# A postnorm attention and mixture-of-experts layer on eight cores: half of the shared down products moved into the last expert, and the gate-weighted rows added by TensorE

**Profiler page.** One profiled execution on the slowest core, in us unless ns is written; L12 is line 12 of the kernel. 1 busy time (PEld: TensorE's weight loads), 2 busy tenths in 40 slices (PEclk: granted clock), 3 DMA queues, 4 the chain that ended last, 5 costly groups with the idle time before them and its releaser, 6 DMA issues.

```text
span 1710.4 us, 26870 instructions; the slowest of 8 cores (1689.5 to 1710.4 us)
## 1 busy us (share of the span) xinstructions
PE 1535.1 (90%) x11613; PEld 926.1 (54%) x11668; DVE 681.1 (40%) x946; ACT 576.1 (34%) x776; POOL 288.3 (17%) x382
## 2 busy tenths in 40 slices
PE   4999996999999999989999889897799798776895
PEld 1444443666666445434485756666586657554342
DVE  2553664777787655711121211222122212110098
ACT  1111335999999411200012223121232223110212
POOL 3001001000000000121131413333233412110000
PEclk9999998999999999999999989999989999888998
DMA  9989997999999997896999999999999999999855
GB/s 159 173 133 133 125 111 104 139 121 127 141 115 117 130 256 180 224 165 144 163 140 224 188 177 202 210 251 169 199 223 266 171 188 217 226 249 191 225 226 221
DMA packets 66533, 304.55 MB, mean 178 GB/s; under 512 B 26976, under 2 KB 27360, under 8 KB 40800
## 3 DMA queue, kind: packets, MB, share of 16 engines
q0 software_dynamic: 49584, 202.65, 77.1%
q1 hardware_dynamic: 15392, 93.90, 16.0%
q10 hardware_dynamic: 1440, 6.29, 1.1%
HBM read 557.36 MB, written 93.45 MB: 381 GB/s over the span
## 4 chain that ended last, share of the span: by engine, by line
PE 64%; DMA 24%; DVE 6%; issue 2%; ACT 1%; POOL 1%; another core or an unknown queue 1%; DVEq 0%; ACTq 0%; POOLq 0%
DMA gu<-wgu 10%; PE pd L1077 9%; PE Sps L901 7%; PE AOps L930 7%; PE pG L1051 6%; PE pU L1059 6%; PE pQ L857 5%; PE pc L940 5%; PE pG L966 5%; PE pU L976 4%; DMA wd<-wdn_b,spidx 3%; PE pK L814 3%; PE pV L836 3%; DMA Ygt<-y1d,idxall 3%; DMA wd<-wdn_b 2%; DVE fin L1698 2%
## 5 line engine op out<-in xcount | busy, mean ns | idle before, releaser
L1181 ACT ACTIVATE F<-Sps 128x1024 bf16<-128x1024 f32 x288 | 280.2, 1024 | 17.6 <-PE Sps L908 17.6
L1051 PE MATMUL pG<-ygT,gu 128*128 128x0 bf16 x1872 | 197.7, 256 | 62.0 <-DMA gu<-wgu 54.3
L1077 PE MATMUL pd<-wd,hT 128*128 128x0 bf16 x1408 | 228.5, 312 | 23.7 <-DMA wd<-wdn_b 13.8
L1210 ACT ACTIVATE gs<-pG 128x512 bf16<-128x512 f32 x143 | 85.2, 597 | 483.9 <-PE pG L1051 306.7
L1051 PEld LDWEIGHTS pG<-ygT,gu 128*128 128x128 bf16 x1872 | 152.9, 102 | 82.4 <-DMA gu<-wgu 57.8
L1663 DVE TENSOR_TENSOR hT<-gs,pU 128x512 bf16<-128x512 bf16 x88 | 60.5, 687 | 343.7 <-PE pU L1059 323.6
L1059 PE MATMUL pU<-ygT,gu 128*128 128x0 bf16 x1872 | 191.3, 251 | 0.8 <-issue 0.7
L901 PE MATMUL Sps<-QTA,KTA 70*128 70x512 bf16 (+3 forms) x768 | 174.5, 329 | 4.5 <-DMA QTA<-r_all 4.4
L1077 PEld LDWEIGHTS pd<-wd,hT 128*128 128x128 bf16 x1408 | 106.4, 99 | 131.3 <-DMA wd<-wdn_b 14.1
L930 PE MATMUL AOps<-F,VA 128*128 128x512 bf16 (+3 forms) x768 | 172.1, 326 | 0.2 <-ACT F L1181 0.2
L1059 PEld LDWEIGHTS pU<-ygT,gu 128*128 128x128 bf16 x1872 | 154.0, 101 | 24.1 <-issue 1.3
(11 more groups left out here) (206 smaller groups left out, 1644.9 us busy)
## 6 DMA issues: line engine op xcount, KB each, us to landing
gu<-wgu POOLq DMA_DIRECT2D x95, 1024.0 KB
wdn_b<-wdn POOLq DMA_DIRECT2D x32, 1408.0 KB, 52.0
wd<-wdn_b SPq DMA_DIRECT2D x32, 1408.0 KB
wqT<-wqt POOLq DMA_DIRECT2D x8, 1024.0 KB, 16.5
woT<-wot POOLq DMA_DIRECT2D x16, 512.0 KB, 16.9
y1f<-ACC SPq DMA_DIRECT2D x8, 1024.0 KB, 5.7
fin<-y1f SPq DMA_DIRECT2D x8, 1024.0 KB
rload<-pk SPq DMA_DIRECT2D x8, 1024.0 KB, 8.6
```

Source lines behind the costliest of these rows:

```text
L1051: i = e.matmul(pG[v % 2][:].shape_from_register(shape), w[:, 128 * a:128 * (a + 1)], yT[:, CAP * a:CAP * (a + 1)].shape_from_register(shap ...
L1077: i = e.matmul(pd[m % 3][:].shape_from_register(shapes[1 + a]), h[fc][:, 128 * a:128 * (a + 1)], wd[d % RWD][:, 512 * fc:512 * (fc + 1)] . ...
L1181: e.activation(F[G % 4][:], Sps[G % 2][:], AF.Exp).then_inc(s_ae, 1)
L1210: e.activation(gs[v % 2][:], pG[v % 2][:], AF.Silu).then_inc(s_es, 1)
```

**Old kernel.**

| what | value |
|---|---|
| time, median of 3 runs | 1718.31 us (1716.5 to 1866.7) |
| the profiled execution: time, span of its slowest core (core 7) | 1712.2 us, 1710.4 us |
| spans of the other cores | 1689.5 to 1705.0 us |
| busy share of TensorE, VectorE, ScalarE, GpSimd | 90%, 40%, 34%, 17% |
| 1440 to 1480 us: TensorE busy, DMA share, moved | 35.50 us, 1.02, 218 GB/s |
| 1480 to 1520 us | 34.84 us, 1.01, 246 GB/s |
| 1520 to 1560 us | 20.08 us, 1.01, 222 GB/s |
| 1560 to 1590 us | 24.80 us, 1.01, 191 GB/s |
| 1590 to 1620 us | 23.12 us, 0.74, 214 GB/s |
| 1620 to 1650 us: TensorE, VectorE busy, DMA share | 30.00 us, 26.24 us, 0.57 |
| 1650 to 1680 us | 30.00 us, 29.61 us, 0.72 |
| 1680 to 1710 us | 10.72 us, 23.10 us, 0.56 |
| read-back of `hTs`: issued, from issue to landing | 1505.08 us, 88.4 us |
| load of a quarter of the shared down weights (`swd`), issue to landing | 40.1 us |

**Task.**

```python
x = layernorm(x + attention(x))          # 32 heads, 8 KV heads, window 1024
probs = softmax(x @ gate_w.T)            # 8 experts, top 2, gates normalised
h = silu(x @ w_gate[e]) * (x @ w_up[e])
down = h @ w_down[e]                     # D_MODEL 2048, D_FFN 1408
routed = sum over e of gates[t, e] * down[e, t]
shared = silu(x @ sw_gate) * (x @ sw_up) @ sw_down
x = layernorm(x + routed + shared)
```

**Modification.** The copy out of PSUM multiplies each routed row by its gate; the gates travel with the token numbers in the slot table. Sixteen of the 32 shared down products (quarters 0 and 1 of each tile) are made among the last expert's units: eight behind the unit of index 3 and eight behind units 4 to 9. VectorE copies them to SBUF (`fq`) and adds the low half of `y1` to them during the last expert's downs. For the high half, TensorE accumulates both quarters in one PSUM tile and adds the two gate-weighted rows of `pk` by matmuls with the identity; for the low half it makes the sum of the two rows. VectorE then does two additions of 1024 columns for a tile. The last expert's `gu` loads go through four ring buffers, two `swd` quarters are loaded during the expert ahead of it, `htd` has one contiguous row for each partition, and the last expert's first three `wd` quarters are loaded behind `hTs`.

```diff
 RGU, RWD, RYG = 7, 3, 5
-SWD_AT = (5, 7, 8, 9)
+LAST_SLOT = (5, 6, 0, 1, 5, 6, 0, 5, 6, 0, 5)
+LAST_SLOT = (5, 6, 0, 1, 5, 6, 0, 5, 6, 0, 5)
+SD_EARLY = {3: 8, 4: 1, 5: 1, 6: 2, 7: 2, 8: 1, 9: 1}
...
+    fq = [sb(f"fq{i}", at, [128, 1024], F32) for i, at in enumerate(
+        (21504, 62464, 90112, 94208, 100352, 104448, 136192, 206848))]
+    yl = [sb(f"yl{i}", at, [128, 1024], F32) for i, at in enumerate(
+        (10240, 14336, 78848, 82944, 179200, 183296, 10240, 14336))]
+    yh = [sb(f"yh{i}", (162816 if i < 4 else 108544 - 16384) + 4096 * i,
+             [128, 1024], F32) for i in range(NT)]
...
-    psd = pG + pU + pd
+    pF = [psum(f"pF{i}", [128, 1024]) for i in range(4)]
...
     for i, u in enumerate(RING):
-        GU_SLOT[u] = i % RGU
-        GU_PREV[u] = RING[i - RGU] if i >= RGU else None
-        if i >= RGU:
-            GU_NEXT[RING[i - RGU]] = u
+        slot = LAST_SLOT[u[1]] if u[0] == NP - 1 else i % RGU
+        same = [w for w in RING[:i] if GU_SLOT[w] == slot]
+        GU_SLOT[u] = slot
+        GU_PREV[u] = same[-1] if same else None
+        if same:
+            GU_NEXT[same[-1]] = u
...
+        def load_shared_down(e, n):
+            if n == 0:
+                e.wait_ge(s_eu, v_done(NP - 2, 9))
+            r = 128 * (4 * NE + n)
+            e.dma_start(swd[n][:], WDN[r:r + 128, :]
+                        ).then_inc(s_swd[n], 16)
         def gather_next(turned):
             if turned and turned[1] % 2:
                 g = 4 * (turned[0] - 1) + turned[1] // 2 + RYG
...
                 load_after(e, main, c)
                 if spill:
                     load_after(e, spill, c)
-                for n in range(4):
-                    if i + 1 == len(GROUPS) and c == SWD_AT[n]:
-                        e.wait_ge(s_eu, v_done(main, c))
-                        r = 128 * (4 * NE + n)
-                        e.dma_start(swd[n][:], WDN[r:r + 128, :]
-                                    ).then_inc(s_swd[n], 16)
+                if i + 2 == len(GROUPS) and c == 9:
+                    load_shared_down(e, 0)
+                if i + 2 == len(GROUPS) and c == 10:
+                    e.wait_ge(s_eu, v_done(main, c))
+                    load_shared_down(e, 1)
+                if i + 1 == len(GROUPS) and c == 7:
+                    e.wait_ge(s_sd, NT)
+                    load_shared_down(e, 2)
+                if i + 1 == len(GROUPS) and c == 9:
+                    e.wait_ge(s_eu, v_done(main, c))
+                    load_shared_down(e, 3)
...
-            e.dma_start(HTD[fc], hst[fc % 2][:]).then_inc(s_hst[fc % 2], 16)
+            e.dma_start(HTD[:, TC * fc:TC * (fc + 1)], hst[fc % 2][:]).then_inc(s_hst[fc % 2], 16)
         load_down(e, 1, 3)
         for pos in range(2, NP - 1):
             if not spilled(pos):
                 for q in range(4):
                     load_down(e, pos, q)
-        for q in range(3):
-            load_down(e, NP - 1, q)
+        def load_low_half(t):
+            e.dma_start(yl[t][:], Y1F[128 * t:128 * (t + 1), 0:1024]
+                        ).then_inc(s_yl[t // 2], 16)
+        def load_high_half(t):
+            e.dma_start(yh[t][:], Y1F[128 * t:128 * (t + 1), 1024:2048]
+                        ).then_inc(s_yh[t // 4], 16)
         e.wait_ge(s_eu, v_done(NP - 2, NF - 1))
-        for t in range(2):
-            e.dma_start(fin[t][:], Y1F[128 * t:128 * (t + 1), :]
-                        ).then_inc(s_yl[t], 16)
         for a in range(4):
             e.wait_ge(s_so[a], SO0 + 16 * len(SPILLS))
         e.wait_ge(s_gtp, 8 * (NP - 1))
         e.wait_ge(s_hst[0], 16 * 6)
         e.wait_ge(s_hst[1], 16 * 5)
-        e.dma_start(hTs[:].rearrange("p (f c) -> p f c", c=TC),
-                    HTD.rearrange("f p c -> p f c")).then_inc(s_hl, 16)
-        load_down(e, NP - 1, 3)
+        e.dma_start(hTs[:], HTD).then_inc(s_hl, 16)
+        load_down(e, NP - 1, 0)
+        load_down(e, NP - 1, 1)
+        load_down(e, NP - 1, 2)
+        e.wait_ge(s_eu, v_done(NP - 1, 3))
+        n = 4 * ORDER[NP - 2] + 3
+        e.wait_ge(s_wcx[n % 4], 16 * (n // 4 + 1))
+        e.dma_start(wdx[:], WDN_B[128 * n:128 * (n + 1), :]
+                    ).then_inc(s_wdx, 16)
         e.wait_ge(s_eu, v_done(NP - 1, NF - 1))
-        for t in range(2, 4):
-            e.dma_start(fin[t][:], Y1F[128 * t:128 * (t + 1), :]
-                        ).then_inc(s_yl[t], 16)
+        e.wait_ge(s_sd, 2 * NT)
+        for t in range(2):
+            load_low_half(t)
+        for t in range(4):
+            load_high_half(t)
+        for i in (1, 2):
+            e.wait_ge(s_ed, d_done(4 * (NP - 2) + i - 1))
+            for t in (2 * i, 2 * i + 1):
+                load_low_half(t)
+        e.wait_ge(s_ya, 2)
+        for t in range(6, NT):
+            load_low_half(t)
+        for t in range(4, NT):
+            load_high_half(t)
         for a in range(4):
             e.wait_ge(s_sc[a], 16 * NE)
+        e.wait_ge(s_ya, 6)
         for t in range(NT + 3):
             if t < NT:
                 if t >= 3:
-                    e.wait_ge(s_fs, 2 * (t - 2))
+                    e.wait_ge(s_sd, 2 * NT + 2 * (t - 2))
                 e.dma_start(rload[t % 3][:],
                             PK[256 * t:256 * (t + 1), :]
                             .rearrange("(p j) d -> p (j d)", j=2)
                 e.wait_ge(s_fy, u + 1)
                 e.dma_start(Y[128 * u:128 * (u + 1), :], fin[u % 4][:]
                             ).then_inc(s_out[u % 4], 16)
-                if u + 4 < NT:
-                    e.wait_ge(s_out[u % 4], OUT0 + 16)
-                    e.dma_start(fin[u % 4][:],
-                                Y1F[128 * (u + 4):128 * (u + 5), :]
-                                ).then_inc(s_yl[u % 4], 16)
         for i in range(4):
             e.wait_ge(s_out[i], OUT0 + 32)
...
         def down_quarter(pos, q, h, group):
             d = 4 * (pos - 1) + q
-            if spilled(pos):
+            w = wd[d % RWD]
+            if d == 4 * (NP - 1) - 1:
+                w = wdx
+                e.wait_ge(s_wdx, 16)
+            elif spilled(pos):
                 e.wait_ge(s_wdo[d % RWD], WDO0 + wd_loads(d))
             else:
                 e.wait_ge(s_wd[d % RWD], wd_loads(d))
...
+        def shared_down_early(u):
+            q, t = u // NT, u % NT
+            if u == 0:
+                e.wait_ge(s_hl, 16)
+                e.wait_ge(s_ee, 16 * (NI - 1))
+            if t == 0:
+                e.wait_ge(s_swd[q], SWD0 + 16)
+            if u >= 3:
+                e.wait_ge(s_sa, u - 2)
+            for fc in range(NF):
+                i = e.matmul(pd[u % 3][:],
+                             hTs[:, TC * fc + 128 * t:TC * fc + 128 * (t + 1)],
+                             swd[q][:, 512 * fc:512 * (fc + 1)],
+                             start=(fc == 0), stop=(fc == NF - 1))
+            i.then_inc(s_sd, 1)
+        u = 0
         e.wait_ge(s_rd, R_CNT)
         for n, (main, spill) in enumerate(GROUPS):
             late = GROUPS[n - 1][1] if n else None
...
                     down_quarter(late, SPILL_DOWN_AT[fc], hTo, None)
                 if turned_at_unit(n, fc):
                     gathered_transposed(*turned_at_unit(n, fc))
+                if n + 1 == len(GROUPS):
+                    for k in range(SD_EARLY.get(fc, 0)):
+                        shared_down_early(u)
+                        u += 1
+            if n + 1 == len(GROUPS):
+                e.wait_ge(s_sa, u)
             columns(main, [(k, k) for k in range(1, 5)])
             e.wait_ge(s_eh, v_of(main, NF - 1) + 1)
             for q in range(4):
                 down_quarter(main, q, hT, n)
-        e.wait_ge(s_hl, 16)
-        for u in range(4 * NT):
-            t, q = u // 4, u % 4
+        def shared_high_half(t):
             if t == 0:
-                e.wait_ge(s_swd[q], SWD0 + 16)
-            if u >= 7:
-                e.wait_ge(s_sa, u - 6)
-            elif u >= 4:
+                e.wait_ge(s_swd[2], SWD0 + 16)
+                e.wait_ge(s_swd[3], SWD0 + 16)
+            elif t == 2:
                 e.wait_ge(s_ee, 16 * NI)
-            for fc in range(NF):
-                i = e.matmul(psd[u % 7][:],
-                             hTs[:, TC * fc + 128 * t:TC * fc + 128 * (t + 1)],
+            elif t >= 3:
+                e.wait_ge(s_sa, 2 * NT + 2 * (t - 3) + 1)
+            for q in (2, 3):
+                for fc in range(NF):
+                    e.matmul(pF[t % 3][:, 512 * (q - 2):512 * (q - 1)],
+                             hTs[:, TC * fc + 128 * t:
+                                 TC * fc + 128 * (t + 1)],
                              swd[q][:, 512 * fc:512 * (fc + 1)],
-                             start=(fc == 0), stop=(fc == NF - 1))
+                             start=(fc == 0), stop=False,
+                             skip_group_check=True)
+        def routed_rows(t, half, bank):
+            for dd in range(2):
+                lo = 1024 * half + 512 * dd
```

(157 more changed lines are left out.)

**Estimate beforehand.** VectorE was taken to bound the end stage, then TensorE at about 6.5 us a tile. A gain of 32 us there, less downs ending some 12 us later, made 20 us: 1698 us predicted, range 1680 to 1716.

**After the run.** Faster: a run takes 0.71% less time than it did.

The changed kernel takes 1704.75 us (median of 14 runs), the kernel before 1716.9 us in the same sessions: a ratio of 0.9929, with a 95% interval of 0.9908 to 0.9951. That is 12 us of the 20 that were forecast, and inside the forecast range. A ratio here is the time of a kernel over that of the kernel before.

What follows compares the result with a forecast made beforehand.

Steps and rivals of the forecast that it cites:

- the pace of the end stage: Behind the last expert's downs: two products and eight more matmuls cost TensorE about 6.5 us a tile, VectorE some 6 us.
- The gain of the end stage: Behind the last expert's downs: the end stage shrinks from 96 to about 64 us, a gain of 32.
- the delay of the downs: In the last expert: early products and read-back make the downs end some 12 us later, near 1627 us.
- the term of 10 to 13 us for the waiting and the end: In the end stage, besides 52 us for eight tiles: last statistics, scale, store and waiting for the first rows.
- The read-back of the shared hidden rows: Ahead of the early products: in one contiguous piece it should still land 10 to 20 us after the third unit.
- 38 us of early products meet only 31 us of waits: In the last expert: sixteen products take 38 us of TensorE, whose weight waits, in some 8 us pieces, total about 31.

**Why the prediction held, and where its steps were off.**

The main cause of the 0.7%: the work behind the last expert's downs, the end stage, became 20.5 us shorter (96.7 to 76.2 us, means of cores 0 to 5). Before, VectorE set its pace with some 10 us a tile, and TensorE needed 9.5 us a tile for its four shared products. The gated additions went from VectorE to TensorE, half of the products into the last expert, and now TensorE sets a pace of 6.48 us a tile. The trace shows who sets the pace; from these numbers both moves were needed, but neither was tried alone. Against the gain, the last expert became 7.5 us longer (112.5 to 120.0 us): its 11 gate-and-up units, among which the 16 early products lie, took 93.9 us instead of 72.3, and its downs 26.2 us instead of 40.2, because the last down quarter is no longer waited for. What sets the units is for the most part the transfers and not those products: with eight of the products all but removed the units took 94.4 us, with 3.9 MB of loads left out 83.9.

The direction, the pace of the end stage and the time within the range were forecast; three steps were not right. The gain of the end stage was put 11.5 us too high and the delay of the downs 2 us too high; the time lies in the range because the range is 36 us wide, and that the second term came so near is in part luck, as its reason held only in part.

- **The end stage was to shrink from 96 to 64 us; it shrank to 76.** The pace was right: 6.5 us a tile forecast for TensorE, 6.48 measured, and TensorE instead of VectorE sets it. Mis-sized was the term of 10 to 13 us for the waiting and the end: it measured 24 us (76.2 less eight tiles of 6.48). From the end of the last matmul to the end of the kernel passed 14.0 us, in which VectorE finishes the last two tiles, ScalarE scales and the last tile is stored. In front of that the first routed rows were waited for by 6.3 us, and TensorE restarted at the lower clock behind it: on core 1 the granted clock was 0.50 (1.2 GHz) from 1631.4 to 1635 us, after 4.86 us without work, and eight matmuls took 3.59 us that take 1.73 one tile later. Most of that wait comes from 8 MB of `y1` that the changed kernel loads ahead of the rows: with a quarter of it loaded behind the first rows it fell to 2.4 us and the end stage to 71.2 us. Handing one of the last tiles to VectorE earlier gained 1.2 us only. The 96 us before had also been read as VectorE's alone; the first 9.5 us of them were TensorE's first four products.
- **The read-back of the shared hidden rows was to land 10 to 20 us late.** It was waited for 2.7 us. The forecast took its issue at 1505 us and its 88.4 us in flight from the kernel before. There the issue stood on SyncE's queue behind three loads that waited for free buffers. With those behind it, core 1 issued it at 1485.71 us instead of 1491.77, and its flight took 21.8 us instead of 90.3: the flight is the larger part. The change also gave the rows one contiguous piece for each partition; which of the two shortened the flight was not tried apart.
- **The downs were to end 12 us later because 38 us of early products meet only 31 us of waits.** They ended 10 us later: the last expert began 2.6 us later and took 7.5 us more. The size was near, the reason held only in part. On the core of the forecast 6.88 of the 31 us stood in front of the last down quarter, where no early product runs, and only two of the other pieces were of some 8 us. With the first eight products reduced to a single matmul each the units took just as long (94.4 against 93.9 us), since the weights of the next unit landed no earlier; with the second eight reduced, 17 us less work gave 4.5 us. With 3.9 MB of down weights left out, and as many matmuls in place, the units took 83.9 us and no wait for weights was left. So the transfers set the units, and the early products lie for the most part in their waits. Asking for the down weights later moved the wait and gained nothing (a time of 0.9947 of the kernel before, against 0.9929): only fewer bytes, or bytes in a stretch with room, helped.

Why the transfers of the units end later than before is argued from the trace and not shown. With four ring buffers instead of seven the weights of seven units, and no longer of four, are asked for during the last expert, two quarters of shared weights go ahead of them on GpSimd's queue, and in the units that queue took 67.8 us of the DMA engines' time instead of 52.6 (means of cores 0 to 5).

The wait in front of the unit of index 4 shows two queues sharing the engines. Core 1 after, two lines of the timeline and one of the view of DMA issues (the last figure is from issue to landing, in us):

```profile
1493.76 0.57 POOL L555 DMA_DIRECT2D gu<-wgu  x1 [1.18 <-PE pU L1101]
...
1504.93 0.32 SPq L805 DMA_DIRECT2D wdx<-wdn_b  x1
...
wdx<-wdn_b SPq DMA_DIRECT2D x1, 1408.0 KB, 25.6
```

The weights of that unit were asked for on GpSimd's queue at 1493.76 us and TensorE waited for them until 1537.83 us; the last down quarter, asked for on SyncE's queue at 1504.93 us, landed 25.6 us later, ahead of them. With all four down quarters asked for only behind that unit, its wait was 0. The Trainium skill, "DMA: Bandwidth & Descriptors", section "SWDGE vs HWDGE vs iDMA", says that the two kinds of queue feed different internal queues of a DMA engine, which serves them in turn; by that rule the later transfer need not wait for the earlier one, and this trace agrees.

What stays open: how much of the last expert's 120 us would be left without the change of the ring to four buffers; that was not tried. In the runs that removed work, both limits lie close: the units took 94 us with the transfers in their way, and 84 us where TensorE's work set them. The times of these runs lie too close to those of the changed kernel to tell them apart; the account rests on the stages of single profiled executions, and in two runs that changed only what comes behind the units, the last expert took 119.7 and 119.8 us against 120.0.

**To carry to other kernels.**

Before moving work into a wait, look at what ends the wait. Where it is a transfer behind full DMA engines, compute placed there can be free as far as the wait reaches (here a first 17 us cost nothing, a second 17 us cost 4.5 us), while bytes can cost their transfer time (3.9 MB less made the units 10 us shorter). A DMA share near 1 does not by itself say that transfers set a stage: in the downs it was 0.97 and TensorE was never idle, and 2 MB less there left them as long as they were. Look for the engine's waits first, count the bytes of a stretch next to its engines' busy time, and put loads that are needed late (here the `y1` halves of the last tiles) behind those that start the next stage. When a pace-setting engine is relieved, the gain ends at the next engine's pace, at its first operand's arrival and at the work behind its last tile, so size all three.

**Not expected of the hardware.**

The queue of GpSimd, whose loads cast f32 to bf16, cost far more engine time for a written byte than the plain loads on SyncE's: on core 1 after, in the units, the first line below, against the second in the downs (packets, MB, share of 16 engines).

```profile
q0 software_dynamic: 1967, 12.22, 70.3%
...
q1 hardware_dynamic: 1948, 7.12, 82.3%
```

That is 12.22 MB in 68.8 us, 178 GB/s, against 7.12 MB in 24.4 us, 292 GB/s. In the units themselves SyncE's queue moved 8.65 MB in 26.9 us, 322 GB/s. How much of the difference is the cast, the f32 source with two bytes read for one written, or the scattered rows that GpSimd's queue carries too, was not taken apart.

After the idle time of 4.86 us in front of the first routed rows TensorE's first eight matmuls of 512 columns took 3.59 us, and eight such matmuls one tile later took 1.73 us. The granted clock of the two stretches on core 1 is the eighth figure, the one behind POOL:

```profile
1631.40:1635.10 3.70, 3.67 (x9) 1.34 (x10) 1.26 (x2) 0.00 (x0) 0.00 (x0) 0.50 0.97 356
1640.20:1660.00 19.80, 19.80 (x94) 8.96 (x92) 15.85 (x27) 7.17 (x6) 0.00 (x0) 1.00 0.68 200
```

0.50 is 1.2 GHz and 1.00 is 2.4 GHz, so the wait cost 1.9 us more than its length. The Trainium skill, "TensorE: Matmul & The Clock Gate", section "Part 1: The HAM clock gate (the "warmup" mystery)", says that an idle array falls to half the pulses and gets all of them back when busy; the trace agrees.
